# First attention of a two-layer kernel: scores formed twice, once transposed, on row and column tiles of TensorE

### Which function is being tuned?

```python
Q = (query @ Wq.T + bq).reshape(B, S, H, dk).transpose(0, 2, 1, 3)      # query = layernorm(x)
K = (key @ Wk.T + bk).reshape(B, S, H, dk).transpose(0, 2, 1, 3)        # key = value = ctx
V = (value @ Wv.T + bv).reshape(B, S, H, dk).transpose(0, 2, 1, 3)
scores = jnp.einsum('bhqd,bhkd->bhqk', Q, K) / jnp.sqrt(jnp.float32(dk))
attn = jax.nn.softmax(scores, axis=-1)
out = jnp.einsum('bhqk,bhkd->bhqd', attn, V).transpose(0, 2, 1, 3).reshape(B, S, D)
return out @ Wo.T + bo
...
x = x + jnp.tanh(g_xattn[0]) * attention(layernorm(x), ctx)
```

### What does the change do?

The first attention gets a function of its own. Each head has 16 rows instead of 8: the projections of the queries and the keys are spread over two halves of 128 rows, with 8 rows of a head followed by 8 spare ones. Scores are formed twice. The first time the queries are in the rows, on four row tiles of 32 rows, only for the maximum of each row, which VectorE writes into a spare column per head. TensorE turns these maxima, VectorE adds them to the queries in the spare row, and the keys have a constant -1 there. The second time the keys are in the rows, on two row tiles of 64 rows, so that the product is already transposed and already less the maximum. ScalarE takes four exponentials of 128x512 a batch. The values and the sums (a product with ones) come from the same column tiles, and VectorE divides 128x128 outputs once. The context is loaded whole at the start.

```diff
-            for dst, src in [(k.wq0[:, :], w["wq0"]), (k.wk0[:, :], w["wk0"]), (k.wv0[:, :], w["wv0"]), (k.bqkv0[:, :], w["bqkv0"]),
+            for dst, src in [(k.wq0[:, :, :], w["wq0"]), (k.wk0[:, :, :], w["wk0"]), (k.wv0[:, :], w["wv0"]), (k.bqkv0[:, :], w["bqkv0"]),
                              (k.headmask[:, :], w["headmask"]), (k.wo0[:, :, :], w["wo0"]),
                              (k.bo0[:, :], w["bo0"].partition_broadcast(128))]:
                 sp.dma_start(dst, src).then_inc(k.att0_in, 16)
+            for g in range(GROUPS):
+                own = slice(GB * g, GB * g + GB)
+                sp.dma_start(k.ctxT[:, own, :], w["ctxT"][own].rearrange("b d s -> d b s")).then_inc(k.ctx_in[g], 16)
 ...
+def first_attention_phase(nc, k, w):
 ...
+        ones_of = t.sb("ones_of", [128, G, G, DK])
+        low = t.sb("low", [128, 2, 8, 16])
+        cx = [t.sb(f"cx{i}", [128, S]) for i in range(2)]
+        qT = [t.sb(f"qT{i}", [128, 2, S]) for i in range(2)]
+        qm = [t.sb(f"qm{i}", [128, 2, S]) for i in range(2)]
+        kraw = [t.sb(f"kraw{i}", [128, 2, S]) for i in range(2)]
+        kM = [t.sb(f"kM{i}", [128, 2, 4, S]) for i in range(2)]
+        v = [t.sb(f"v{i}", [128, G, U, G, DK]) for i in range(2)]
+        pT = [t.sb(f"pT{i}", [128, HEADS, S]) for i in range(2)]
+        inv = t.sb("inv", [128, S])
+        oT = [t.sb(f"oT{i}", [128, S]) for i in range(2)]
+        sc_ps = [t.ps(f"sc_ps{g}", [128, 2, 2, S]) for g in range(4)]
+        st_ps = [t.ps(f"st_ps{i}", [128, 4, S]) for i in range(2)]
+        in_ps = t.ps("in_ps", [128, 4, S])
+        o_ps = t.ps("o_ps", [128, 4, S])
 ...
+            def project_k(b):
+                if early(b, 1):
+                    for g in range(GROUPS):
+                        pe.wait_ge(k.ctx_in[g], 16)
+                elif early(b, 2):
+                    pe.wait_ge(q_ready, 1)
+                else:
+                    pe.wait_ge(qm_ready, b - 1)
+                for s in range(2):
+                    mm = nc.tensor.matmul(in_ps[:, s, :], k.wk0[:, s, :], k.ctxT[:, b, :], start=True, stop=True)
+                mm.then_inc(k_made, 1)
+            def turn_x(b, q):
+                pe.wait_ge(xn_ready, b + 1)
+                pe.wait_ge(kraw_ready, b + 1)
+                nc.tensor.transpose(in_ps[:, 0, :], xn[q][:, :], k.ident[:, :]).then_inc(xnT_made, 1)
+            def project_q(b, q):
+                pe.wait_ge(xnT_ready, b + 1)
+                for s in range(2):
+                    mm = nc.tensor.matmul(in_ps[:, s, :], k.wq0[:, s, :], xnT[q][:, :], start=True, stop=True)
+                mm.then_inc(q_made, 1)
+            def project_v(b, q):
+                if early(b, B - 1) or not isinstance(b, int):
+                    pe.wait_ge(q_ready, b + 2)
+                else:
+                    pe.wait_ge(qm_ready, b)
+                pe.wait_ge(cx_ready, b + 1)
+                nc.tensor.matmul(in_ps[:, 0, :], cx[q][:, :], k.wv0[:, :], start=True, stop=True).then_inc(v_made, 1)
+            def scores(b, q):
+                pe.wait_ge(q_ready, b + 1)
+                pe.wait_ge(kM_ready, b + 1)
+                if not early(b, 1):
+                    pe.wait_ge(low_ready, b)
+                for s in range(2):
+                    for g in range(4):
+                        r = 32 * g
+                        j = 2 * (g % 2)
+                        mm = nc.tensor.matmul(sc_ps[g][:, s, :, :].rearrange("p a k -> p (a k)"), qT[q][r:r + 32, s, :],
+                                              kM[q][r:r + 32, s, j:j + 2, :].rearrange("p a k -> p (a k)"),
+                                              start=True, stop=True)
+                mm.then_inc(sc_made, 1)
+            def turn_low(b):
+                pe.wait_ge(low_ready, b + 1)
+                pe.wait_ge(v_ready, b + 1)
+                for s in range(2):
+                    mm = nc.tensor.transpose(in_ps[:, s, :], low[:, s, :, :].rearrange("p i r -> p (i r)"), k.ident[:, :])
+                mm.then_inc(lowT_made, 1)
+            def shifted_scores(b, q, s):
+                if s == 0:
+                    pe.wait_ge(qm_ready, b + 1)
+                if s or not early(b, 1):
+                    pe.wait_ge(exp_done, 2 * b + s)
+                for j in range(4):
+                    for i in range(2):
+                        r = 64 * i
+                        mm = nc.tensor.matmul(st_ps[i][:, j, :], kM[q][r:r + 64, s, j, :], qm[q][r:r + 64, s, :],
+                                              start=True, stop=True)
+                mm.then_inc(st_made, 1)
+            def values(b, q):
+                pe.wait_ge(exp_done, 2 * b + 2)
+                pe.wait_ge(v_ready, b + 1)
+                pe.wait_ge(bo_full, 1) if early(b, 1) else pe.wait_ge(x_ready, b)
+                for part in range(2):
+                    for hh in range(G):
+                        for u in range(U):
+                            held = v[q][:, hh, u, :, :] if part == 0 else ones_of[:, hh, :, :]
+                            mm = nc.tensor.matmul(o_ps[32 * u:32 * u + 32, part, :], held.rearrange("p c d -> p (c d)"),
+                                                  pT[q][:, G * u + hh, :], start=(hh == 0), stop=(hh == G - 1))
+                mm.then_inc(o_made, 1)
+            def project_out(b, q):
+                pe.wait_ge(o_ready, b + 1)
+                nc.tensor.matmul(o_ps[:, 2, :], oT[q][:, :], k.wo0[:, 0, :], start=True, stop=True).then_inc(y_made, 1)
+            def step(i, par):
+                n = 2 * i + par
+                if runs(n, 1):
+                    scores(n + 1, 1 - par)
+                if runs(n, 2):
+                    project_k(n + 2)
+                shifted_scores(n, par, 0)
+                if runs(n, 2):
+                    turn_x(n + 2, par)
+                if runs(n, -1):
+                    values(n - 1, 1 - par)
+                if runs(n, 2):
+                    project_q(n + 2, par)
+                shifted_scores(n, par, 1)
+                if runs(n, 1):
+                    project_v(n + 1, 1 - par)
+                if runs(n, -1):
+                    project_out(n - 1, 1 - par)
+                if runs(n, 1):
+                    turn_low(n + 1)
 ...
+        def _(act):
+            def take_k(b, q):
+                act.wait_ge(k_made, b + 1)
+                if not early(b, 2):
+                    act.wait_ge(kM_ready, b - 1)
+                for s in range(2):
+                    last = nc.scalar.activation(kraw[q][:, s, :], in_ps[:, s, :], ACT.Identity, bias=k.bqkv0[:, 2 + s:3 + s])
+                last.then_inc(kraw_ready, 1)
+            def take_xnT(b, q):
+                act.wait_ge(xnT_made, b + 1)
+                if not early(b, 2):
+                    act.wait_ge(q_made, b - 1)
+                nc.scalar.activation(xnT[q][:, :], in_ps[:, 0, :], ACT.Copy).then_inc(xnT_ready, 1)
+            def take_q(b, q):
+                act.wait_ge(q_made, b + 1)
+                if not early(b, 2):
+                    act.wait_ge(qm_ready, b - 1)
+                for s in range(2):
+                    last = nc.scalar.activation(qT[q][:, s, :], in_ps[:, s, :], ACT.Identity, bias=bqs[:, s:s + 1], scale=scale)
+                last.then_inc(q_ready, 1)
+            def take_v(b, q):
+                act.wait_ge(v_made, b + 1)
+                if not early(b, 2):
+                    act.wait_ge(o_made, b - 1)
+                out, src = masked_v(q)
+                nc.scalar.activation(out, src, ACT.Copy).then_inc(v_ready, 1)
+            def exponentials(b, q, s):
+                act.wait_ge(st_made, 2 * b + s + 1)
+                if s == 0 and not early(b, 2):
+                    act.wait_ge(o_made, b - 1)
+                for i in range(2):
+                    h = 8 * s + 4 * i
+                    last = nc.scalar.activation(pT[q][:, h:h + 4, :], st_ps[i][:, :, :], ACT.Exp)
+                last.then_inc(exp_done, 1)
+            def step(i, par):
+                n = 2 * i + par
+                if runs(n, 2):
+                    take_k(n + 2, par)
+                exponentials(n, par, 0)
+                if runs(n, 2):
+                    take_xnT(n + 2, par)
+                    take_q(n + 2, par)
+                exponentials(n, par, 1)
+                if runs(n, 1):
+                    take_v(n + 1, 1 - par)
 ...
+        def _(pool):
+            def mask_k(b, q):
+                pool.wait_ge(kraw_ready, b + 1)
+                if not early(b, 2):
+                    pool.wait_ge(sc_made, b - 1)
+                    pool.wait_ge(st_made, 2 * (b - 1))
+                for s in range(2):
+                    last = nc.gpsimd.tensor_tensor(kM[q][:, s, :, :], rows(kraw[q][:, s, :], 4), wide(k.headmask[:, :], S), ALU.mult)
+                last.then_inc(kM_ready, 1)
+            def hold_ctx(b, q):
+                if not early(b, 2):
+                    pool.wait_ge(v_made, b - 1)
```

(233 more changed lines are left out.)

### What does the profiler show before the change?

The page is one execution under the profiler, slowest core; times in us unless marked ns, Lnnn a source line. Parts: engine busy times, 40 slices in busy tenths (PEclk is TensorE's granted clock), DMA queues, the critical chain, the costliest instruction groups (busy, mean ns, idle before and its releaser), DMA issues. The chain is left out here.

```text
span 703.9 us, 15891 instructions
## 1 busy us (share of the span) xinstructions
PE 574.5 (82%) x4546; PEld 469.2 (67%) x4547; DVE 357.1 (51%) x941; ACT 401.7 (57%) x1542; POOL 292.3 (42%) x297
## 2 busy tenths in 40 slices
PE   1899999985992699970889999999999995502996
PEld 1466666655680699960878888888888884502995
DVE  4477878773720144424356555566555563440453
ACT  1799999952422234420586777777766773120663
POOL 3666665642377154443542222222222223053344
PEclk9999999996897799995899999999999999555999
DMA  3012221216011222214010101011010500013231
GB/s 90 4 54 60 68 78 54 77 49 181 23 50 53 50 70 68 69 48 119 13 49 6 50 5 49 6 51 48 4 48 4 176 1 7 2 63 116 61 101 41
DMA packets 32363, 38.17 MB, mean 54 GB/s; under 512 B 7105, under 2 KB 24897, under 8 KB 31777
## 3 DMA queue, kind: packets, MB, share of 16 engines
q1 hardware_dynamic: 28544, 29.33, 14.9%
q0 software_dynamic: 3776, 8.31, 3.3%
HBM read 29.32 MB, written 13.92 MB: 61 GB/s over the span
## 5 line engine op out<-in xcount | busy, mean ns | idle before, releaser
L617 POOL TENSOR_TENSOR att_probs<-att_probs,att_inv 128x512 f32<-128x512 f32 x128 | 133.0, 1040 | 221.3 <-DVE att_inv L697 221.3
L521 ACT ACTIVATE att_probs<-att_probs,att_low 128x128 f32<-128x128 f32 x256 | 99.0, 392 | 0.0
L521 ACT ACTIVATE att_probs<-att_sc_ps,att_low 128x128 f32<-128x128 f32 x256 | 90.1, 380 | 1.7 <-DVE att_low L671 1.2
L674 DVE SCALAR_TENSOR_TENSOR att_probs<-att_sc_ps,att_bias 128x512 f32<-128x512 f32 x64 | 44.2, 691 | 80.0 <-PE att_sc_ps L326 73.3
L336 PEld LDWEIGHTS att_t_ps<-kept_ident,att_probs 128*128 128x128 f32 x512 | 60.1, 142 | 33.1 <-issue 23.5
L336 PE MATMUL att_t_ps<-kept_ident,att_probs 128*128 128x128 f32 x512 | 77.7, 274 | 3.2 <-DVE att_pT L692 2.7
L1111 ACT ACTIVATE ffn_xt<-ffn_bank 128x128 f32<-128x128 f32 x62 | 17.2, 278 | 103.4 <-PE ffn_bank L1031 103.4
L1160 POOL DMA_INDIRECT slots<-ffn_rowbuf,ffn_slot x48 | 48.9, 1019 | 55.4 <-ACT ffn_rowbuf L1088 21.2
L1043 PE MATMUL ffn_bank<-ffn_xt,ffn_upw 128*128 128x128 f32 x496 | 70.2, 286 | 1.9 <-ACT ffn_xt L1111 1.5
L322 PE MATMUL att_sc_ps<-att_kT,att_qT 128*128 128x512 f32 x128 | 71.2, 645 | 0.3 <-issue 0.3
L326 PE MATMUL att_sc_ps<-att_ctxT,att_qT 128*128 128x128 f32 x512 | 69.9, 280 | 0.5 <-DVE att_probs L674 0.5
(11 more groups left out here) (164 smaller groups left out, 1013.6 us busy)
## 6 DMA issues: line engine op xcount, KB each, us to landing
kept_wup<-in_up SPq DMA_DIRECT2D x16, 256.0 KB, 3.0
kept_wdn<-in_down SPq DMA_DIRECT2D x16, 256.0 KB, 3.2
ffn_xin<-slots SPq DMA_DIRECT2D x23, 128.5 KB, 2.3
ffn_xin<-slots SPq DMA_DIRECT2D x39, 65.0 KB, 1.9
slots<-in_padding SPq DMA_DIRECT2D x8, 260.0 KB, 3.9
slots<-in_padding SPq DMA_DIRECT2D x8, 257.0 KB, 3.9
att_ctxT<-in_ctxT SPq DMA_DIRECT2D x32, 64.0 KB, 1.8
ffn_z<-outs SPq DMA_DIRECT2D x8, 256.0 KB, 4.7
```

The costliest lines, as they stand in the source:

```text
L521: last = nc.scalar.activation(p[:, hh, :], src[:, hh, :], ACT.Exp, bias=low[U * q + g][:, hh:hh + 1], scale=-1.0, accum_out=total[U * q + ...
L617: nc.gpsimd.tensor_tensor(p, p, wide(inv[U * q + g][:, :], S), ALU.mult).then_inc(probs_ready, 1)
L674: nc.vector.scalar_tensor_tensor(out=p, in0=sc_ps[g % SB][:, :, :], scalar=-scale, in1=rows(bias[q][:, :], G), op0=ALU.mult, op1=ALU.add). ...
```

### What were the times without the change?

| | before |
|---|---|
| median of three runs | 708.59 us (706.31 to 710.78) |
| the profiled execution, its own time | 706.15 us |
| its span in the profile | 703.9 us |
| TensorE busy in the span | 574.5 us (82%) |
| ScalarE busy | 401.7 us (57%) |
| VectorE busy | 357.1 us (51%) |
| GpSimd busy | 292.3 us (42%) |

### What was predicted before the run?

TensorE was to bound the first attention: 7.6 us of products plus a 0.9 us wait made 8.5 us a batch, 3 us more over 16 batches; with 4 us at the start, the sum was 715 us, range 694 to 752.

### Did it help?

| | before, runs beside it | after |
|---|---|---|
| median | 709.31 us (706.31 to 710.78) | 724.42 us (722.75 to 726.59) |
| the profiled execution, its own time | 706.15 us | 724.69 us |
| its span in the profile | 703.9 us | 722.9 us |
| first attention ends at | 159.6 us | 178.0 us |

A forecast was written before the change was run, and what follows sets the result against it.

The forecast's parts named there:

- TensorE would decide once ScalarE was relieved: First attention's steady loop: ScalarE falls to about 4.5 us a batch, leaving TensorE to set the batch time.
- the products of a batch would take 7.6 us: TensorE, per batch: scores 1.1, shifted scores 2.2, values and totals twice 1.08, six projection products 1.7, three transposes 0.4 us.
- the price of 1.1 us for the scores: First attention, per batch: scores cost 1.1 us if row tiles run side by side as well as column tiles do.
- the rival case: First attention: row tiles' weight loads follow one another; a batch some 10.5 us, kernel about 750 us; no chance given.
- one new wait of 0.9 us a batch: Turned maxima share a bank with the value projection: 1.2 us plus copy about 0.3 us, less 0.6 us of products.
- the 8.5 of the prediction: First attention: one batch takes 8.5 us, from 7.6 us of TensorE products plus the 0.9 us wait.
- 4 us on the wait for the whole context: Kernel start: waits for all context, 1 MB beyond what the first 12 us move at 123 GB/s; 4 us.
- 16 batches x 0.2 us + 4 us: First attention: 16 batches each 0.2 us longer, 3 us more, plus 4 us for the start.

### Why was the prediction right and where it was wrong?

The prediction was 715 us, some 6 us above the kernel before, and it held a kernel slower by over 1% to be the likeliest case (0.43). Measured were 724.42 us against 709.31: 15.1 us more, 2.2% by the ratio. The direction was right, and the rise was more than twice the forecast.

**What held.** The prediction said that TensorE would decide once ScalarE was relieved, and, if row tiles ran side by side, that the products of a batch would take 7.6 us. Measured were 7.80 us in a batch of 9.12: by the distances of their starts the six projections took 2.0 us instead of 1.7 and the three transposes 0.7 instead of 0.4, the values and sums 1.9 instead of 2.2. That the row tiles share the time is seen in their rows: 16 passes of 256 columns on four row tiles end within 1.15 us, where one product of two passes of 512 columns took 1.12 us on the whole array, four times the columns in the same time. So the price of 1.1 us for the scores was right, and the rival case, weight loads of row tiles one after the other with a batch of 10.5 us and 750 us in all, did not come.

**The step that failed: one new wait of 0.9 us a batch.** The prediction took TensorE's idle time from one chain: the turning of the row maxima waits for the copy of the projected values out of PSUM, which stands behind the second pair of exponentials on ScalarE. That wait came, and nearly at its size, 0.81 us a batch. What failed is that it was taken for the only one. A second chain starts at the same place, the end of the second shifted scores (the second half of the scores formed with the keys in the rows): GpSimd's masking of the keys two batches ahead writes the buffer which these scores read, takes 2.04 us, and the scores of the next step wait for it. The prediction spoke of GpSimd only as relieved, and it is: 11.35 us busy in 44. In the trace after the change TensorE stands still for 0.81 us ahead of the turned maxima and then for another 0.51 and 0.38 us in turn ahead of the scores, 1.26 us a batch on the mean, and the end of it is set by the mask. With 7.80 us of products a batch took 9.05 us on the mean, not the 8.5 of the prediction.

**The main cause of the slowdown** is that pair of waits. From 45 to 153 us TensorE stood still for 1.0 us in all in the kernel before, and for 15.1 us in the kernel after, over twelve batches. With the masking split so that only half of it lies behind the shifted scores, the kernel took 719.1 us instead of 724.4. With the value copy moved ahead of the exponentials it took 724.5 us, no change, because the mask still ended last. With both edits it took 710.7 us, 1.0022 of the kernel before (1.0000 to 1.0043). The two chains run side by side, so either one covers the other: cutting the one that ends last gains 5.3 us, cutting the other nothing, cutting both 13.7 us. This shows the cause by taking it away, since neither edit removes any arithmetic. In the profiles the twelve steady batches alone gained 11.3 us. One reservation: some 0.9 us of the gain lies in the first batches, where TensorE's clock was higher with both edits (an estimate: these two batches took 3.1 us less, and their waits 2.2 us less).

**What the rewrite is worth without the waits.** Almost nothing, and that is the second half of the answer. TensorE was already full before (busy 43.33 of the 44 us from 36 to 80), and the products of a batch fell only from about 8.2 to 7.8 us, since scores are now formed twice and a product with ones is added where 16 transposes went. ScalarE's saving of more than half of its time lay beside the path. With both waits shortened a batch takes 8.11 us instead of 8.29, and the slower start takes that back: in the profiles the first attention then ends at 163.1 us, 3.5 us later than before.

**The start.** The prediction put 4 us on the wait for the whole context, from the 123 GB/s that the first 12 us had moved before. In the traces the first key projection came only 1.2 us later, and the same 12 us moved 182 GB/s. But the steady loop began 3.0 us later, the rest being a longer way to the first scores, and the first two batches of the loop took 20.9 us, from the scores of 30.95 us to those of 51.81, where before two batches took 16.5, from 27.91 to 44.41 us: another 4.4 us, for which the prediction had no term. Most of that goes with TensorE's clock (the last item below): six groups of matmuls in these two batches took 3.3 us more than the same groups later at full speed, an estimate from the distances of their starts. So the 18.4 us of the phase are 3.0 of start, 4.4 in the first two batches and 11.0 in the other fourteen with the end of the loop (126.2 us instead of 115.2). The start was not tried by itself on the chip; its parts are read from the traces.

In the sum, 16 batches x 0.2 us + 4 us was forecast; in the two profiled executions some 14 x 0.8 + 4.4 + 3.0 us came, and between the medians 15.1 us.

### What carries over to other kernels?

When one engine is relieved, follow every wait that the new order puts between the last reader of a buffer and the next writer of it, also on an engine that is nearly idle: an idle engine with 2 us of work behind the last read of a double buffer can set the period. Where two waits begin at the same event, an experiment on one of them can show little gain or none (here 5.3 us and nothing, both together 13.7); cut both before either is called innocent. The wait for the mask could be split by the halves that are really read, which cost no buffer.

### What did the runs show of the hardware?

Row tiles overlap in their weight loads too. A single load of 128 columns lasts 0.19 us in its record, on 32 rows, on 64 or on the whole array. Yet the 16 loads for the scores on four row tiles take 0.75 us and those for the shifted scores on two row tiles 0.97 us, 47 and 61 ns each; four loads for the key projection on the whole array, with their products between them, take 0.52 us, 130 ns each. Under "Key Properties", the Trainium skill's page "TensorEngine Tiling (Array Packing)" says that different tiles can load weights and multiply in parallel; these rows agree.

A reciprocal on VectorE is dear by the element: 128x128 out of PSUM took 0.96 us (line 480), where a product of the same shape took 0.29 us (line 484). Here TensorE was busy all the while, with the query projection and the second shifted scores.

TensorE's clock came late and went once more at the start. A stretch after the change:

```profile
36.00:45.00 9.00, 6.61 (x56) 5.12 (x58) 2.69 (x5) 3.35 (x10) 2.27 (x3) 0.81 0.01 2
```

The granted clock of 0.81 is a mean: 1.00 from 36 to 41 us and 0.57 from 41 to 45, so mostly the lower level of 1.2 GHz there and 2.4 GHz for the rest. TensorE had stood still for 1.10 us ahead of 36.90, 1.03 us ahead of 40.15 and 0.47 us ahead of 41.02. The scores of the third batch, at 41.02, took 1.66 us instead of 1.15, and the shifted scores at 43.77 took 1.70 instead of 1.16. With the value copy alone moved, where the third batch's scores waited for 1.03 us, the stretch was granted 0.81 too; in both runs with the mask split these scores did not wait, the stretch was granted 1.00, and they took 1.15 us. It is one profiled execution each, so that this wait brought the clock down is not shown.

From 24 to 36 us the granted clock reads 1.00, although the scores of 30.95 took 2.09 us: in that stretch the durations tell more than the granted clock. TensorE had stood still for 2.69 us ahead of 30.34. Before the change it was busy without a gap from 21.29 to 29.59 us, and the four transposes of 27.91 took 0.60 us, as later at full speed.
